# Attention on one core: values matmuls of a group in one run, queries a slot later, 1/sum spread through device memory

### What is the reference?

```python
x = x + moe(x, ...)                       # B=2, N=512, DIM=128
xn = layernorm(x, g_in)
q = (xn @ Wq).reshape(b, n, 16, 64).transpose(0, 2, 1, 3) * scale
k, v = split(xn @ Wkv)                    # one head of 64; a null key and value in front
sim = einsum('bhid,bjd->bhij', q, k) + bias
sim = where(causal and kept, sim, -max)
attn = softmax(sim, axis=-1)
out = einsum('bhij,bjd->bhid', attn, v).reshape(b, n, 1024) @ Wo
x = x + layernorm(out, g_out)
```

### Which lines change?

The three pieces of the values matmuls become one run in slot 0, two steps after the scores. The queries' matmuls move from slot 1 to slot 2, and the copies out of their bank from slot 2 to slot 3. 1/sum of every step but the last is transposed in blocks of 32 by VectorE, written to device memory by one DMA, and read back by two DMAs that broadcast a row to 64 partitions; SyncE waits for the write before it issues the reads. On SyncE the bias load now stands behind this trip of batch 0 and ahead of that step's query copies. GpSimd's causal fill moves behind its work on batch 0's inverse. The last step keeps the former way.

```diff
-    PIECES = [([0], (0, 2)), ([1, 3], (1, 3)), ([2], (4,))]
@@ evacuate
-                engine.wait_ge(pv_ps, len(PIECES) * n - len(PIECES))
+                engine.wait_ge(pv_ps, n - 1)
@@ sync
+            def inverse_out(p, b):
+                sp.wait_ge(inv_rows_ok, ordinal(p, b) + 1)
+                if p > 0:
+                    sp.wait_ge(inv_in[b], 32 * p)
+                sp.dma_start(inv_dram[b].rearrange("r a i -> a r i"), inv_rows[:, b, :]).then_inc(inv_out[b], 16)
+
+            def inverse_in(p, b):
+                sp.wait_ge(inv_out[b], 16 * p + 16)
+                if p > 0:
+                    sp.wait_ge(head_ok, ordinal(p - 1, b) + 1)
+                for h in range(2):
+                    sp.dma_start(inv_wide[h * D:(h + 1) * D, b, :],
+                                 inv_dram[b:b + 1, h * QT:(h + 1) * QT].rearrange("x t a i -> x (t a i)").broadcast_to([D, S])).then_inc(inv_in[b], 16)
...
             def body(p, par, j):
-                if p + 1 >= PAIRS:
-                    return
                 for b in range(B):
-                    copy_queries(p + 1, b)
-                if p + 2 < PAIRS:
-                    sp.wait_ge(neg_ok, NU * ordinal(p, B - 1) + NU)
-                    load_bias(p + 2, par)
+                    one = back(p, b, 1)
+                    by_dma = one and one != (PAIRS - 1, B - 1)
+                    if by_dma:
+                        inverse_out(*one)
+                        inverse_in(*one)
+                    if b == 0 and p > 0 and p + 1 < PAIRS:
+                        sp.wait_ge(neg_ok, NU * ordinal(p - 1, B - 1) + NU)
+                        load_bias(p + 1, 1 - par)
+                    if p + 1 < PAIRS:
+                        copy_queries(p + 1, b)
@@ vector: invert, normalise
+                nc.vector.reciprocal(inv_sum[:, b, 0:R], full_sum[:, b, :]).then_inc(inv_ok, 1)
+                if (p, b) != (PAIRS - 1, B - 1):
+                    if p > 0:
+                        dve.wait_ge(inv_out[b], 16 * p)
+                    dve.wait_ge(inv_ok, ordinal(p, b) + 1)
+                    nc.vector.transpose(inv_rows[:, b, :], inv_sum[:, b, :]).then_inc(inv_rows_ok, 1)
...
-                dve.wait_ge(wide_ok, ordinal(p, b) + 1)
+                if (p, b) == (PAIRS - 1, B - 1):
+                    dve.wait_ge(wide_ok, 1)
+                else:
+                    dve.wait_ge(inv_in[b], 32 * p + 32)
@@ tensor
-                if piece == 0 and any_step(p, b, 1):
+                if any_step(p, b, 1):
                     pe.wait_ge(head_ok, n)
-                for k in tiles_k:
+                for k in range(QT):
...
-                        if i >= 3 and one:
-                            weigh_values(*one, i - 3)
                         if i == 0 and two:
-                            weigh_values(*two, 2)
-                        if i == 1 and (p + 1 < PAIRS):
+                            weigh_values(*two)
+                        if i == 2 and (p + 1 < PAIRS):
...
                             queries(p + 1, b, 1 - par, X_BANK)
-                        if i == 4 and one and not drain:
-                            inverse_wide(*one)
```

More of the change, by code:

```diff
@@ L161, in moe_then_attention_program @@
         full_sum = sb("full_sum", [P, B, R])
-        inv_sum = sb("inv_sum", [P, B, R])
-        inv_rep = sb("inv_rep", [P, B, QT, 2 * D])
+        inv_sum = sb("inv_sum", [P, B, 32])
+        inv_rows = sb("inv_rows", [P, B, 32])
+        inv_rep = sb("inv_rep", [P, QT, 2 * D])
+        inv_dram = nc.dram_tensor("inv_dram", [B, 32, P // 32, 32], f32, kind="Internal").ap()
         inv_wide = sb("inv_wide", [P, B, S])
@@ L183, in moe_then_attention_program @@
         inv_rep_ok, wo_sum_ok = sems("inv_rep_ok wo_sum_ok")
+        inv_out, inv_in = sems("inv_out inv_in", B)
+        inv_zero, inv_rows_ok = sems("inv_zero inv_rows_ok")
         bias_ok, null_now_ok = sems("bias_ok null_now_ok", 2)
@@ L427, in inverses @@
                 pool.tensor_tensor(full_sum[:, b, :], row_sum[:, b, :], null_exp[:, b, :], ALU.add).then_inc(sum_ok, 1)
-                if any_step(p, b, 2):
-                    pool.wait_ge(wide_ps, n - 1)
                 pool.wait_ge(inv_ok, n + 1)
-                pool.tensor_copy(inv_rep[:, b, :, :].rearrange("p t (h d) -> p h t d", h=2),
-                                 inv_sum[:, b, :].rearrange("p (h t) -> p h t", h=2).unsqueeze(3).broadcast_to([P, 2, QT, D])).then_inc(inv_rep_ok, 1)
+                if (p, b) == (PAIRS - 1, B - 1):
+                    pool.tensor_copy(inv_rep[:].rearrange("p t (h d) -> p h t d", h=2),
+                                     inv_sum[:, b, 0:R].rearrange("p (h t) -> p h t", h=2).unsqueeze(3).broadcast_to([P, 2, QT, D])).then_inc(inv_rep_ok, 1)
             def body(p, par, j):
@@ L437, in body @@
                     return
-                if p + 1 < PAIRS:
-                    causal(1 - par, j + par)
                 if p + 2 < PAIRS:
@@ L447, in body @@
                     inverses(p, b)
+                    if b == 0 and p + 1 < PAIRS:
+                        causal(1 - par, j + par)
             loop(body)
@@ L530, in body @@
                         last, two = back(p, b, 1), back(p, b, 2)
-                        if two and i == 0:
-                            act.wait_ge(wide_ps, ordinal(*two) + 1)
+                        if two == (PAIRS - 1, B - 1) and i == 0:
+                            act.wait_ge(wide_ps, 1)
+                            act.wait_ge(head_ok, ordinal(*two) - 1)
                             nc.scalar.activation(inv_wide[:, two[1], :], X_BANK[:], ACT.Copy).then_inc(wide_ok, 1)
-                        if i == 2 and (p + 1 < PAIRS):
-                            queries_hi(p + 1, b, X_BANK)
                         if (p, b) == (0, 0):
@@ L542, in body @@
                                 first_queries_hi(1)
+                        if i == 3 and (p + 1 < PAIRS):
+                            queries_hi(p + 1, b, X_BANK)
                         done = lagged(p, b, i, LAG)
@@ L568, in _ @@
             step(nc.vector.memset(weightT[:].bitcast(f32), 0.0))
+            nc.vector.memset(inv_sum[:], 0.0).then_inc(inv_zero, 1)
             dve.wait_ge(xT_ps, 2)
@@ L758, in invert @@
                 dve.wait_ge(sum_ok, ordinal(p, b) + 1)
-                nc.vector.reciprocal(inv_sum[:, b, :], full_sum[:, b, :]).then_inc(inv_ok, 1)
-            def normalise(p, b):
-                dve.wait_ge(pv_ps, len(PIECES) * ordinal(p, b) + len(PIECES))
-                dve.wait_ge(wide_ok, ordinal(p, b) + 1)
+                if p == 0:
+                    dve.wait_ge(inv_zero, 1)
+                nc.vector.reciprocal(inv_sum[:, b, 0:R], full_sum[:, b, :]).then_inc(inv_ok, 1)
[4 more added lines that the diff above has]
+                    nc.vector.transpose(inv_rows[:, b, :], inv_sum[:, b, :]).then_inc(inv_rows_ok, 1)
+            def normalise(p, b):
+                dve.wait_ge(pv_ps, ordinal(p, b) + 1)
+                if (p, b) == (PAIRS - 1, B - 1):
+                    dve.wait_ge(wide_ok, 1)
+                else:
+                    dve.wait_ge(inv_in[b], 32 * p + 32)
                 nc.vector.tensor_tensor(headsT[:, half(b)], PV_BANK[:], inv_wide[:, b, :], ALU.mult).then_inc(head_ok, 1)
@@ L1018, in lagged_any, with weigh_values @@
                 return p - (d + 1 - b) // 2, (b + d) % 2, i - slots + d * SLOTS
-            def weigh_values(p, b, piece):
+            def weigh_values(p, b):
                 n = ordinal(p, b)
-                tiles_k, banks = PIECES[piece]
-                for i in banks:
+                for i in (SLOTS - 2, SLOTS - 1):
                     evacuated(pe, p, b, i)
-                if piece == 0 and any_step(p, b, 1):
+                if any_step(p, b, 1):
                     pe.wait_ge(head_ok, n)
-                for k in tiles_k:
+                for k in range(QT):
                     w = (QT - k) * P
@@ L1031, in weigh_values, with inverse_wide @@
                         last = mm(PV_BANK[h * D:(h + 1) * D, k * P:S], v_sb[:, b * QT + k, :],
-                                  probsT[:, b, h, at_j[k]:at_j[k] + w], k == 0, k == 2, loose=True)
+                                  probsT[:, b, h, at_j[k]:at_j[k] + w], k == 0, k == QT - 1, loose=True)
                 last.then_inc(pv_ps, 1)
[L1035 to L1044, removed]
+            def inverse_wide():
+                pe.wait_ge(inv_rep_ok, 1)
                 for t in range(QT):
-                    last = nc.tensor.transpose(X_BANK[:, cols(t)], inv_rep[:, b, t, :], ident[:])
+                    last = nc.tensor.transpose(X_BANK[:, cols(t)], inv_rep[:, t, :], ident[:])
                 last.then_inc(wide_ps, 1)
@@ L1093, in body @@
                         if drain and (b, i) == (0, 3):
-                            inverse_wide(*one)
-                        if i >= 3 and one:
-                            weigh_values(*one, i - 3)
+                            inverse_wide()
```

(10 more changed lines are left out.)

### Where does the old version spend its time?

The page is one execution under the profiler, slowest core; times in us unless marked ns, Lnnn a source line. Parts: engine busy times, 40 slices in busy tenths (PEclk is TensorE's granted clock), DMA queues, the critical chain, the costliest instruction groups (busy, mean ns, idle before and its releaser), DMA issues.

```text
span 222.5 us, 4222 instructions
## 1 busy us (share of the span) xinstructions
PE 207.4 (93%) x1312; PEld 152.1 (68%) x1312; DVE 158.7 (71%) x472; ACT 132.6 (60%) x373; POOL 51.7 (23%) x140
## 2 busy tenths in 40 slices
PE   6996999969799999999999999999999999999950
PEld 2664696869676776868677776867777686777730
DVE  5588989765994867659485766858476775857485
ACT  2614303406976677777776777767676776767400
POOL 6370035020410141123014113301411230101111
PEclk9969999997999999999999999999999999999995
DMA  5859200000327760884498087539617862400003
GB/s 147 220 129 370 106 1 0 0 0 4 82 61 172 210 141 13 179 243 87 87 221 213 8 187 222 112 76 236 173 40 158 231 132 53 88 3 1 1 5 93
DMA packets 22861, 25.07 MB, mean 113 GB/s; under 512 B 4910, under 2 KB 15287, under 8 KB 22839
## 3 DMA queue, kind: packets, MB, share of 16 engines
q1 hardware_dynamic: 22838, 24.80, 44.5%
HBM read 13.26 MB, written 0.52 MB: 62 GB/s over the span
## 4 chain that ended last, share of the span: by engine, by line
PE 84%; DVE 6%; issue 3%; ACT 2%; DMA 2%; POOL 1%; POOLq 0%; DVEq 0%
PE bank L832 63%; PE bank L1013 16%; PE bank L1046 4%; DMA x_sb<-x_dram 2%; PE bank L852 1%; POOL rstd L372 1%; ACT hidden L523 1%; PE bank L924 1%; DVE hidden L604 1%; DVE weightT L634 1%; ACT q_both L498 0%; POOLq L59 0%; ACT q_one L500 0%; DVE x_sb L788 0%; DVE stats L771 0%
## 5 line engine op out<-in xcount | busy, mean ns | idle before, releaser
L752 DVE CUSTOM_DVE_ANT_0 neg_s<-bank,bias_sb,neg_null_now 128x512 f32<-128x512 f32 (+3 forms) x128 | 65.8, 544 | 43.2 <-PE bank L832 43.0
L523 ACT ACTIVATE hidden<-neg_s,neg_max 128x512 f32<-128x512 f32 (+3 forms) x128 | 70.8, 555 | 29.3 <-DVE neg_max L752 29.1
L1013 PE MATMUL bank<-ident,hidden 128*128 128x128 f32 x320 | 48.7, 275 | 0.1
L832 PE MATMUL bank<-k_hi,q_both 128*128 128x512 f32 (+3 forms) x128 | 45.6, 362 | 1.1 <-ACT q_one L500 1.1
L832 PE MATMUL bank<-probsT,v_sb 128*64 128x512 f32 (+3 forms) x256 | 44.6, 451 | 0.0
L1013 PEld LDWEIGHTS bank<-ident,hidden 128*128 128x128 f32 x320 | 36.5, 141 | 2.7 <-issue 0.4
L832 PEld LDWEIGHTS bank<-k_hi,q_both 128*128 128x128 f32 x128 | 24.5, 191 | 19.9 <-DVE neg_max L752 17.6
L832 PE MATMUL bank<-k_lo,q_one 65*128 65x512 f32 (+3 forms) x128 | 37.9, 326 | 0.0
L252 ACT ACTIVATE probsT<-bank 128x512 f32<-128x512 f32 x40 | 23.8, 594 | 18.0 <-PE bank L1013 17.9
L254 DVE COPY probsT<-bank 128x512 f32<-128x512 f32 x40 | 27.4, 685 | 1.4 <-PE bank L1013 1.4
L832 PEld LDWEIGHTS bank<-k_lo,q_one 65*128 65x128 f32 x128 | 24.6, 192 | 1.0 <-issue 0.2
(11 more groups left out here) (150 smaller groups left out, 273.7 us busy)
## 6 DMA issues: line engine op xcount, KB each, us to landing
bias_sb<-fside_16xSxS_dram SPq DMA_DIRECT2D x8, 512.0 KB, 5.3
q_both<-q_hi SPq DMA_DIRECT2D x28, 128.0 KB, 2.4
q_both<-q_lo SPq DMA_DIRECT2D x28, 128.0 KB, 2.4
q_one<-q_hi SPq DMA_DIRECT2D x28, 128.0 KB, 2.4
bias_sb<-fside_16xSxS_dram SPq DMA_DIRECT2D x8, 384.0 KB, 4.5
bias_sb<-fside_16xSxS_dram SPq DMA_DIRECT2D x8, 256.0 KB, 3.6
bias_sb<-fside_16xSxS_dram SPq DMA_DIRECT2D x8, 128.0 KB, 2.6
x_sb<-x_dram SPq DMA_DIRECT2D x1, 512.0 KB, 4.1
```

Source lines behind the costliest of these rows:

```text
L523: nc.scalar.activation(probs[:, b, h, at_t[t]:at_t[t] + w], neg_s[:, (b + i) % 2, off:off + w], ACT.Exp, bias=neg_max[:, b, h * QT + t:h * ...
L752: nc.vector.tensor_tensor_reduce(out=neg_s[:, (b + i) % 2, off:off + w], in0=S_BANK[(b + i) % 2][:, off:off + w], in1=bias_sb[:, par, h, a ...
L832: return nc.tensor.matmul(o, a, b, start=start, stop=stop, skip_group_check=loose)
L1013: last = nc.tensor.transpose(T_BANK[(b + i) % 2][:, cols(c)], probs[:, b, h, at:at + P], ident[:])
```

### How fast was the old version?

| what | value |
|---|---|
| median of 3 runs | 225.86 us (224.26 to 225.95) |
| the profiled execution | 224.18 us, span of the trace 222.5 us |
| TensorE matmul busy | 207.4 us (93%) |
| VectorE, ScalarE, GpSimd busy | 158.7 (71%), 132.6 (60%), 51.7 us (23%) |
| chain that ended last, by engine | TensorE 84%, VectorE 6% |
| probabilities times values on TensorE | 44.6 us, 256 records |
| 1/sum copied to `inv_wide` on ScalarE | 9.5 us, 16 times |
| 1/sum spread on GpSimd | 9.8 us, 16 times |

### Faster or slower?

| what | before | after |
|---|---|---|
| median of 4 runs each | 225.06 us | 253.09 us (252.06 to 256.1) |
| ratio | | 1.124, 95% interval 1.114 to 1.133 |
| span of the trace | 222.5 us | 250.4 us |
| mean granted TensorE clock, share of full speed | 0.973 | 0.907 |
| TensorE matmul busy | 207.4 us (93%) | 206.4 us (82%) |

What follows compares the result with a forecast made beforehand. TensorE bound the kernel before; with the change, one chain around two steps on SyncE's queue. Six pairs lose about 0.8 us each, two gain 1.2 each: +2.5 us, likeliest 228.5 us, range 217 to 236.

Steps and rivals of the forecast that it cites:

- a round over two steps: On SyncE's queue: inverse's trip, bias load, query copies behind it, next pair's scores; predicted to replace TensorE as the bound.
- Slot 1 was to come 1.7 us later: On TensorE, the values run ahead of slot 1's scores was to delay them, from 2.8 us of values per step.
- A step free of the round: A pair not waiting for the query copies was to take 18.4 us, against 19.6 before.
- Two saved starts: On TensorE, two of three starts of the values matmuls go away in each step, 0.17 us each.
- The 0.41 us per step of the transposes of 1/sum: On TensorE, the four transposes of 1/sum go away in each step, saving 0.41 us.
- A pair in the round: The last query copy was to land 20.4 us after the step's start; six such pairs lose about 0.8 us each.
- From the pair's first scores to the bias load: Reciprocal with new transpose at 6.7 us, write about 2.4, two reads 1.2: bias load 10.3 us into the step.
- The trip itself: SyncE sends the inverse out and waits for it, about 2.4 us, as for a query copy.
- From the bias load to the next pair's first scores: Bias landed after 6.9 us, six query copies queued behind at 0.6 each, 3.6 more minus some overlap.
- The two other pairs: The two pairs outside the six that wait for the copies were to gain 1.2 us each.
- the theory: SyncE's queue holds one chain around two steps, with the query copies queued behind the bias load and the next scores waiting.

### Why the prediction had the direction right and the size wrong

**The cause.** The kernel went from 225 to 253 us mainly because the query copies of the next pair landed too late, once in each of six pairs. They were issued right behind the pair's bias load of 1280 KB, and that load had been put behind a trip of 1/sum through device memory which, where the reciprocal stands in VectorE's program, starts only after slot 1. TensorE waited 24.3 us for these copies; with the bias load cut to 16 of its 128 rows, at the same place and with nothing else changed, it waited 1.3 us and the kernel took 217.79 us. With the load moved ahead of the trip, all bytes kept, it took 228.07 us.

**What was right.** The prediction said that TensorE, the bound before, would be replaced by a round over two steps: trip, bias load, copies behind it, next scores, values run, reciprocal. The trace shows this round link by link. Slot 1 was to come 1.7 us later, as the values run stands ahead of it: at full clock the way from a step's first scores to slot 1's went from 1.66 to 3.39 us (the terms given for it, 2.8 us less two starts and four fifths of that, make nearer 2). A step free of the round was put at 9.2 us (18.4 a pair): one without a wait ran from 152.15 until TensorE went idle at 161.2, 9.1 us.

The gains on TensorE behind that figure were less well sized. Two saved starts of 0.17 us per step were to give 5.4 us in sixteen steps, and the values run alone in the former kernel took 218.37 us instead of 223.89. That the totals agree is in part luck: most of its pairs took 18.48 us instead of 19.78, which is 0.65 a step and not 0.34. The 0.41 us per step of the transposes of 1/sum taken away does fit: the shortest pairs of the kernel with the small bias load, which has no such transposes, took 17.63 us, 0.42 a step less than the 18.48.

**What was wrong: three terms of the sum.** A pair in the round was put at 20.4 us; six pairs were to lose 0.8 us each and the two others to gain 1.2 each, +2.5 us in all. In the traces the six pairs took 140.7 us together (72.27 to 212.98), 23.5 each, against 119.0 before (69.26 to 188.26), 19.8 each (the prediction had 19.6). That is 21.7 of the 27.9 us between the two spans; the first and the last pair make up the rest.

- *From the pair's first scores to the bias load: 10.3 us predicted, 12.1 measured* in the mean of the five pairs that began behind a wait (11.6 to 12.5; 141.14 to 153.25 in one of them), and 10.8 in the one that did not (72.27 to 83.09). The sum took the values run and its neighbours at full clock. But a TensorE that has waited 4.3 us comes back with a granted clock of 0.64 over the next 6.4 us: the run took 3.66 us instead of the 2.38 that it took in the next step at full clock, and scores, transposes and run together 6.2 instead of 4.0. The trip itself was priced well: 2.0 us from the write's issue to the reads', against 2.4. The Trainium skill, "TensorE: Matmul & The Clock Gate", section "HAM oscillation — how this bites in real kernels", describes a kernel in which a wait for a DMA in each tile lets the clock fall each time; the trace agrees, with 0.64 behind the wait and 1.00 in the step without one.
- *From the bias load to the next pair's first scores: 10.1 us predicted, 11.6 measured* in the mean of six (10.8 to 12.5; the longest is 153.25 to 165.73). The sum took the bias's landing alone (6.9 us) and 0.6 us for each copy behind it. In fact bias and copies held each other up: in that pair the bias had landed by 163.93, 10.7 us after its first issue, and the last copy 6.9 us after its own, where a copy had taken 2.4 in the median. The largest part of the load, 512 KB, took 7.3 us in the median against 5.3 before, and 5.7 when the copies were issued ahead of it. The Trainium skill, "DMA: Bandwidth & Descriptors", section "Queues, rings and completion order", says that an engine takes one queue's descriptors in order but may finish a later one's write earlier; the late copies behind the load fit the first half, and no run here shows the second.
- *The two other pairs: a gain of 1.2 us each predicted, a loss of 3.1 and 3.3 measured.* The first pair took 25.5 us instead of 22.4, with a granted clock of 0.50 from 56 to 60 us where it had been 1.00. It took 25.5 with the small bias load as well, but 21.3 in the former kernel with the values run alone, so this loss belongs to the rest of the change and not to the bias load or the run; the queries' matmuls a slot later are the likely part, but none was tested by itself. The last pair with the end took 37.5 us instead of 34.2; with the small bias load, and so without the wait ahead of it, 35.3.

The first two errors fed each other: the longer wait lowers the clock, and the lower clock delays the next trip. Between the changed kernel and the one with the small bias load, waiting for the copies (24.3 against 1.3 us) and slower matmuls (206.4 us busy against 194.8) make up 34.6 us, which is the whole difference of the two spans (250.4 against 215.8).

**What the change's parts are worth.** The run of values matmuls gains 5.5 us in the former kernel, and costs 16 us inside the round (236.99 us with the three pieces put back). Before, the bias load stood behind the query copies of both batches; a version that keeps it there beside the trip, or one in which the trip, the bias load and the copies do not meet at all, was not tried.

**Where I had to mend the theory.** I took the place in SyncE's program for the whole cause. With the bias loads issued by GpSimd at the head of the pair, the kernel still took 250.8 us: there the load met batch 1's copies, and TensorE waited for those (18.6 us in six waits). And with the copies ahead of the bias behind the trip it took 230.05 us, with VectorE waiting 23.3 us for the bias. The cause that fits all these runs is two transfers that are both late and share the DMA engines; which of them suffers is a matter of order, and of the orders tried the dear ones are those in which TensorE itself waits for the copies.

### What carries over to other kernels?

Before a wait is put on an in-order queue that also issues loads, follow the round: does what stands behind the wait have to land before the work that feeds the wait's next turn? If so, add up the whole round with shared transfers at their common cost, and compare it with the bound engine's time for the same steps. When a forecast ends with TensorE waiting several microseconds in every turn, price the work after the wait at the lower clock as well. And look at the first and the last turn by themselves: here they lost 6 us where a gain was forecast.

### What did the runs show of the hardware that was not expected?

A second issuing queue gave no separate road: with the bias loads on GpSimd's queue, copies issued on SyncE's at the same time took up to 8.7 us to land, against 2.4 in the median before. The Trainium skill, "DMA: Bandwidth & Descriptors", section "Queues, rings and completion order", says that each DMA engine takes turns between the queues that have work for it; this trace agrees: from 148 to 153 us, with both in flight, 267 packets of the load's queue and 205 of SyncE's began, some of each in every microsecond.

Waits of nearly the same sum cost very different times: 23.3 us of VectorE's waits for the bias left the kernel at 230.05 us with a mean granted clock of 0.954, and 24.3 us of TensorE's waits for the copies at 253.09 us with 0.907. In the first kernel TensorE had work for part of that time and waited 11.3 us for VectorE, never more than 2.7 at once; in the second its waits for the copies were up to 4.5 us long.
